# Scan: the two lower parts of the fronts as one 64-column recurrence, residues on POOL, lag of three

**Profiler page.** The page is one execution under the profiler, slowest core; times in us unless marked ns, Lnnn a source line. Parts: engine busy times, 40 slices in busy tenths (PEclk is TensorE's granted clock), DMA queues, the critical chain, the costliest instruction groups (busy, mean ns, idle before and its releaser), DMA issues.

```text
span 501.1 us, 16229 instructions; the slowest of 8 cores (493.9 to 501.1 us)
## 1 busy us (share of the span) xinstructions
PE 377.3 (75%) x6189; PEld 348.0 (69%) x6189; DVE 414.0 (83%) x1635; ACT 193.6 (39%) x617; POOL 159.4 (32%) x132
## 2 busy tenths in 40 slices
PE   0050559954979888934978888952999996999997
PEld 0050559923968877813967878822999996999996
DVE  2699978657579998796388999687999996999997
ACT  1510237632554655423454645524011776011110
POOL 3599930100244444670244444626000000000121
PEclk9995759975999999965899999965899998799999
DMA  8950000000110000010111100000000000000011
GB/s 200 272 124 0 1 1 2 0 0 14 31 33 19 21 19 21 0 22 13 26 29 26 23 20 19 2 0 1 5 6 5 5 7 3 5 5 7 20 29 27
DMA packets 8237, 13.29 MB, mean 27 GB/s; under 512 B 3408, under 2 KB 4944, under 8 KB 7872
## 3 DMA queue, kind: packets, MB, share of 16 engines
q1 hardware_dynamic: 7664, 11.22, 9.3%
q10 hardware_dynamic: 432, 0.78, 0.6%
q0 software_dynamic: 64, 0.26, 0.3%
HBM read 7.73 MB, written 0.79 MB: 17 GB/s over the span
## 4 chain that ended last, share of the span: by engine, by line
PE 50%; DVE 34%; issue 8%; ACT 5%; DMA 2%; SPq 0%; DVEq 0%; ACTq 0%
PE bank L674 23%; PE bank L533 5%; PE bank L592 4%; DVE taps L1012 3%; PE bank L610 3%; PE bank L574 3%; DVE taps L1022 3%; PE bank L619 3%; DVE xs L1107 3%; PE bank L705 3%; DMA x_rows<-in_x 2%; DVE taps L1010 2%; DVE x_rows L1175 2%; DVE zsum L1113 2%; DVE ln_stats L1118 1%
## 5 line engine op out<-in xcount | busy, mean ns | idle before, releaser
L674 PE MATMUL bank<-fronts,w_part 112*128 112x32 bf16 x4572 | 142.1, 179 | 13.4 <-DVE fronts L1285 7.9
L674 PEld LDWEIGHTS bank<-fronts,w_part 112*128 112x128 bf16 x4572 | 138.7, 97 | 16.8 <-issue 5.4
L592 PE MATMUL bank<-w_conv,taps 128*128 128x288 f32 x504 | 78.1, 302 | 0.1
L1257 DVE TENSOR_TENSOR fronts<-bank,below 112x32 f32<-112x32 f32 x512 | 74.9, 187 | 3.6 <-DVE below L1267 1.4
L592 PEld LDWEIGHTS bank<-w_conv,taps 128*128 128x128 f32 x504 | 71.3, 191 | 1.1 <-issue 0.6
L437 POOL TENSOR_TENSOR qk_lo<-qk_now,qk_hi 128x384 fp32r<-128x384 f32 x30 | 31.6, 1054 | 118.3 <-ACT v_ring L837 112.8
L533 PE MATMUL bank<-w_att,taps 128*128 128x288 f32 x224 | 43.0, 345 | 27.6 <-DVE taps L1028 27.6
L1267 DVE TENSOR_TENSOR below<-fronts 112x64 f32<-112x64 f32 x258 | 61.7, 239 | 0.3 <-DVE fronts L1251 0.3
L533 PEld LDWEIGHTS bank<-w_att,taps 128*128 128x128 f32 x224 | 37.2, 226 | 28.1 <-DVE taps L1028 15.9
L498 POOL TENSOR_TENSOR total<-total,cols_h 112x128 f32<-112x128 f32 x14 | 6.4, 456 | 139.5 <-ACT cols_h L934 139.5
L705 PE MATMUL bank<-fronts,one_part 112*128 112x128 bf16 (+3 forms) x195 | 43.1, 226 | 0.7 <-ACTq L923 0.4
(11 more groups left out here) (174 smaller groups left out, 755.5 us busy)
## 6 DMA issues: line engine op xcount, KB each, us to landing
raw_dw<-in_taps SPq DMA_DIRECT2D x2, 1296.0 KB, 11.1
taps_c<-taps SPq DMA_DIRECT2D x48, 40.0 KB, 2.0
taps_c<-taps SPq DMA_DIRECT2D x48, 36.0 KB, 2.0
out_sum<-total SPq DMA_DIRECT2D x16, 48.0 KB, 1.7
x_rows<-in_x SPq DMA_DIRECT2D x2, 288.0 KB, 7.8
raw_pw<-in_pw SPq DMA_DIRECT2D x2, 288.0 KB, 9.9
raw_dw<-in_taps_lo SPq DMA_DIRECT2D x2, 288.0 KB, 11.9
x_rows<-in_x SPq DMA_DIRECT2D x2, 256.0 KB, 8.6
```

The costliest lines, as they stand in the source:

```text
L592: pe.matmul(ps_qkv[b % 2][:, 0:3 * CQ], pass_pixels(p, o % SLOTS, b), w_conv[l][:, p, :], start=(p == 0), stop=False)
L674: mm = pe.matmul(out, w_part[part][0:SPAN, 3 * way + du, :], front[:, :, du:du + U], start=first and du == 0, stop=last and du == 2, skip_ ...
L1257: dve.tensor_tensor(fronts[0:SPAN, m, part, 1:1 + U], ps_lower[part][m % 2][0:SPAN, 0:U], below[0:SPAN, (m - LAG) % BELOWS, part - 1, :], ...
```

**Old kernel.**

- Time, median of 3 runs: 502.67 us (502.64 to 502.83)
- Profiled execution, span of its slowest core: 501.1 us (cores 493.9 to 501.1)
- Busy: PE, PEld, DVE, ACT, POOL: 75%, 69%, 83%, 39%, 32%
- Scan, first run: first front copied, first lead's add, last lead's add: 344.0, 346.2, 418.4 us
- Scan, second run: first front copied, first lead's add, last lead's add: 424.3, 424.9, 494.8 us
- Mean step of the second run, from its leads: (494.8 - 424.9) / 125: 0.56 us
- Granted TensorE clock, 440 to 490 us: 1.00

**Computes.**

```python
    def _L3_conv_ref(x, down_w, down_b, right_w, right_b, left_w, left_b):
        def step(w, b):
            def f(carry, inp):
                nxt = inp + _conv1d(carry, w, b)      # 5 taps, 48 -> 48 channels
                return (nxt, nxt)
            return f
        xs = jnp.moveaxis(x, 2, 0)
        d0 = xs[0]
        _, d_rest = jax.lax.scan(step(down_w, down_b), d0, xs[1:])
        D = jnp.concatenate([d0[None], d_rest], 0)
        seq = jnp.concatenate([D[Hh - 3::-1], D[Hh - 1:Hh]], 0)
        u0 = D[Hh - 1]
        _, u_rest = jax.lax.scan(step(down_w, down_b), u0, seq)
        U = jnp.concatenate([u0[None], u_rest], 0)[::-1]
        ws = jnp.moveaxis(jnp.moveaxis(U, 0, 2), 3, 0)
        # the same two scans over the columns, with right_w and left_w
        ...
    x = x + _L3_conv_ref(_gn(x), L3_conv_down_w, L3_conv_down_b, L3_conv_right_w, ...)
```

**Modification.** LAG goes from 2 to 3. The two lower parts get one PSUM tile with four slots of 32 columns (two steps by two parts): one late group of three matmuls of 64 columns a step, one semaphore, and one VectorE add of 64 columns. Their products with the second part of the weights are made for two steps and both parts at once (three matmuls of 128 columns every second step), those with the third part for two steps (three of 64 columns). POOL computes the residues, through a ring of 8 instead of 4, and adds its sums to the output in between. The four copies that begin the output ("total") move from POOL, ahead of the scan, to ScalarE, between the third and the sixth of the first run's sums.

```diff
 DOWN, RIGHT, LEFT = range(3)
 SWEEP = H - 1
 LAST = 2 * SWEEP
-LAG = 2
-BELOWS = 4
+LAG = 3
+GROUP_SLOTS = 2
+BELOWS = 8
 SUM = 4
 COS_SIN, COS_MINUS_SIN, COS, SIN = range(4)
 PASSES, TAPS, ATT_PASSES = 11, 9, 7
...
         LEADS = LAST
         FIRST_REST = LAG
         SECONDS, THIRDS = LAST + LAG, LAST + 2 * LAG
-        PARTED = range(SWEEP + 1, SWEEP + 5)
-        def rests_to(run_, m, part):
-            return ((SECONDS, THIRDS)[part - 1] - FIRST_REST + 1) * run_ + max(0, m - FIRST_REST + 1)
+        PARTED = range(SWEEP + 1, SWEEP + 6)
+        def rests_to(run_, m):
+            return (THIRDS - FIRST_REST + 1) * run_ + max(0, m - FIRST_REST + 1)
+        def lowers_at(m):
+            return (1, 2) if m <= SECONDS else (2,)
         def source_of(run_, n):
...
                 gain(l, FIRST_HALF)
-            pool.wait_ge(gn_ready, NORM_SCAN + 1)
-            for h in range(2):
-                for par in range(2):
-                    src = x_rows[HALF * h:HALF * h + HALF, 1:1 + HALF_ROWS, :].rearrange("p (v q) w -> p q w v", q=2)[:, par]
-                    pool.tensor_copy(total[HALF * par:HALF * par + HALF, :, U // 2 * h:U // 2 * (h + 1)], src).then_inc(total_built, 1)
-            pool.wait_ge(total_built, 4)
-            for i in range(INPUT_SUMS, LAST_ADDED):
+            def belows(run_, s):
+                at = 0 if s <= LAST else 1
+                if at == 0:
+                    pool.wait_ge(lead_ready, (LAST + 1) * run_ + s + 1)
+                wait(pool, lower_ready, rests_to(run_, s))
+                pool.tensor_tensor(below[0:SPAN, s % BELOWS, at:, :], fronts[0:SPAN, s, at:2, 1:1 + U], upper(s, at, 2 - at)[:, :, 1:1 + U], ALU.subtract).then_inc(below_ready, 1)
+            def add_to_total(i):
                 first, k = batches(1)[i]
                 pool.wait_ge(sum_read, SUMS[0] + i + 1)
                 at = slice(2 * SWEEP + 1 - first - k, 2 * SWEEP + 1 - first)
                 pool.tensor_tensor(total[0:SPAN, at, :], total[0:SPAN, at, :], cols_h[0:SPAN, at, :], ALU.add).then_inc(summed, 1)
+            for run_ in range(2):
+                if run_ == 1:
+                    pool.wait_ge(total_built, 4)
+                added = {s + PARTS + 1: i for s, i in batch_ready(run_).items() if run_ == 1 and INPUT_SUMS <= i < LAST_ADDED}
+                for s in range(SECONDS + 1):
+                    belows(run_, s)
+                    if s in added:
+                        add_to_total(added[s])
+                for s in sorted(added):
+                    if s > SECONDS:
+                        add_to_total(added[s])
         @block.tensor
         def _(pe):
...
             def rest_way(run_, m, part):
                 return way_of(run_, max(m - LAG * part, 1))
-            def rest_out(m, part):
-                return ps_lower[part][m % 2][:, 0:U].rearrange("p (n u) -> p n u", u=U)
-            def rest_early(run_, m, part):
-                if LAG + 1 <= m <= (SECONDS, THIRDS)[part - 1]:
-                    product(rest_out(m, part), 1, rest_way(run_, m, part), upper(m - 3, part - 1), True, False)
-                    if part == 2 and m >= 2 * LAG + 1:
-                        product(rest_out(m, part), 2, rest_way(run_, m, part), upper(m - 5, 0), False, False)
-                    n = m - LAG * part
-                    if n in PARTED:
-                        pe.matmul(rest_out(m, part), one_part[0:SPAN, :], upper(source_of(run_, n) + LAG * part, part)[:, :, 1:1 + U],
+            def rest_out(m, part, slots=1, parts=1):
+                t = ps_lower[(m // GROUP_SLOTS) % 2][:, 0:GROUP_SLOTS * 2 * U].rearrange("p (n q u) -> p n q u", q=2, u=U)
+                return t[:, m % GROUP_SLOTS:m % GROUP_SLOTS + slots, part - 1:part - 1 + parts]
+            def uppers(s0, part, slots=1, parts=1):
+                t = fronts[0:SPAN, s0:s0 + slots, part:part + parts, :]
+                return t.bitcast(BF16).rearrange("p s n (u two) -> p s n two u", two=2)[:, :, :, 1, :]
+            def spread_over(run_, order, m, part, slots, parts, ahead, first, last):
+                front = uppers(m - 1 - ahead, part - order, slots, parts)
+                for du in range(3):
+                    mm = pe.matmul(rest_out(m, part, slots, parts), w_part[order][0:SPAN, 3 * rest_way(run_, m, part) + du, :], front[:, :, :, du:du + U],
+                                   start=first and du == 0, stop=last and du == 2, skip_group_check=True)
+                return mm
+            def one_way(run_, slots, parts):
+                return len({rest_way(run_, m, part) for m in slots for part in parts}) == 1
+            def rest_ahead(run_, g, order):
+                parts = (1, 2) if order == 1 else (2,)
+                slots = [m for m in range(g, g + GROUP_SLOTS) if m > LAG * order and m <= THIRDS]
+                if slots and slots[-1] <= SECONDS and one_way(run_, slots, parts):
+                    spread_over(run_, order, slots[0], parts[0], len(slots), len(parts), LAG * order, order == 1, False)
+                    return
+                first = order == 1
+                for m in slots:
+                    for part in lowers_at(m):
+                        if part in parts:
+                            spread_over(run_, order, m, part, 1, 1, LAG * order, first, False)
+                            first = False
+            def rest_late(run_, m):
+                parts = lowers_at(m)
+                for part in parts:
+                    if m - LAG * part in PARTED:
+                        pe.matmul(rest_out(m, part), one_part[0:SPAN, :], uppers(source_of(run_, m - LAG * part) + LAG * part, part)[:, :, :, 1:1 + U],
                                   start=False, stop=False, skip_group_check=True)
-            def rest_late(run_, m, part):
-                product(rest_out(m, part), 0, rest_way(run_, m, part), upper(m - 1, part), m == FIRST_REST, True).then_inc(lower_done[part], 1)
+                first = m == FIRST_REST
+                if one_way(run_, [m], parts):
+                    mm = spread_over(run_, 0, m, parts[0], 1, len(parts), 0, first, True)
+                else:
+                    for part in parts:
+                        mm = spread_over(run_, 0, m, part, 1, 1, 0, False, part == 2)
+                mm.then_inc(lower_done, 1)
             def sum_part(run_, i, part):
                 first, k = batches(run_)[i]
...
                     if s < LAST:
                         product(ps_lead[:, 0:U].rearrange("p (n u) -> p n u", u=U), 0, way_of(run_, s + 1), upper(s, 0), True, True).then_inc(lead_done, 1)
                     if m >= FIRST_REST:
-                        for part in (1, 2):
-                            rest_early(run_, m, part)
-                        for part in (1, 2):
-                            wait(pe, lower_ready[part], rests_to(run_, min(s, THIRDS if part == 2 else SECONDS), part))
-                            if m <= (SECONDS, THIRDS)[part - 1]:
-                                rest_late(run_, m, part)
+                        wait(pe, lower_ready, rests_to(run_, s))
+                        rest_late(run_, m)
+                    if s % GROUP_SLOTS:
+                        rest_ahead(run_, s + 3, 1)
+                    else:
+                        rest_ahead(run_, s + 2, 2)
                     for i, part in sums.pop(s, []):
                         sum_part(run_, i, part)
-                pe.wait_ge(lower_ready[2], rests_to(run_, THIRDS, 2))
+                pe.wait_ge(lower_ready, rests_to(run_, THIRDS))
                 for s in sorted(sums):
                     for i, part in sums[s]:
                         sum_part(run_, i, part)
...
             for i, (first, k) in enumerate(batches(0)):
+                if 2 <= i < 6:
+                    h, par = divmod(i - 2, 2)
+                    src = x_rows[HALF * h:HALF * h + HALF, 1:1 + HALF_ROWS, :].rearrange("p (v q) w -> p q w v", q=2)[:, par]
+                    act.copy(total[HALF * par:HALF * par + HALF, :, U // 2 * h:U // 2 * (h + 1)], src).then_inc(total_built, 1)
                 act.wait_ge(sum_done, i + 1)
                 src = ps_sum[i % 2][:, 0:k * U].rearrange("p (n u) -> p n u", u=U)
                 if first <= SWEEP:
...
                     dve.wait_ge(sum_saved if run_ == 0 else sum_read, batch + 1 + (SUMS[0] if run_ else 0))
                 dve.tensor_tensor(fronts[0:SPAN, n, 0, 1:1 + U], ps_lead[0:SPAN, 0:U], x, ALU.add).then_inc(lead_ready, 1)
-            def rest(run_, m, part):
-                dve.wait_ge(lower_done[part], rests_to(run_, m, part))
+            def rest(run_, m):
+                part = lowers_at(m)[0]
+                at = U * (2 * (m % GROUP_SLOTS) + part - 1)
+                dve.wait_ge(lower_done, rests_to(run_, m))
                 dve.wait_ge(below_ready, (SECONDS + 1) * run_ + m - LAG + 1)
-                dve.tensor_tensor(fronts[0:SPAN, m, part, 1:1 + U], ps_lower[part][m % 2][0:SPAN, 0:U],
```

(22 more changed lines are left out.)

**Estimate beforehand.** It took the loops, no longer the vector engine's queue, to bound the scan; 9 (lower loop) - 3 (stalls) + 2.3 (lag) - 5.7 (start) made about +2.5 us, so 505 us, range 495 to 515.

**Effect.** Run time went up by 1.8%.

The changed kernel takes 511.6 us against 502.75 us: slower by 1.75%, a ratio of 1.0175 (95% interval 1.0153 to 1.0196). The profiled execution took 510.5 us; its slowest core spans 508.6 us, where the kernel before spans 501.1. One of its four runs, at 518.1 us, had one die at a lower clock, and the ratio leaves it out.

The account below looks back on a forecast made before the run.

Parts of the forecast that it names:

- VectorE would no longer bind and the loops would: In the scan: with the residue and one lower add off VectorE, its queue stops setting the pace; 0.57 us a step.
- the lead's loop: In each scan step, from the lead's add to its matmuls to the next add: claimed to stay at 0.52 us.
- The lower loop at 0.57 us a step, +9 us in the sum: In the scan, 64-column add and matmuls: 0.57 us a step against 0.535, some +9 us over two runs of 126 steps.
- the lead's 0.52 us: In the scan's start: 0.27 us from matmuls to add plus 0.25 us from add to the next matmuls, nothing in the way.
- The lower clock: TensorE in the scan's new waits: falling to its lower clock was the long side of the range, with no size given.
- The stalls, 3 us to be saved: In the scan: fewer instructions should stall less, saving about 3 us; the mean step was 0.56 us against a steady 0.535.
- The lag of three, +2.3 us: In both scan runs: a lag of three adds two steps to each, four in all, +2.3 us.
- The start, -5.7 us: At the scan's start: copies of total moved from POOL to ScalarE, three steps done some 5.7 us sooner.

**Why the prediction was right in direction and too small in size.**

The kernel became slower, 511.6 us against 502.75, because each step of the scan now waits for one loop that is 64 columns wide: the joint add of the two lower parts on VectorE, the late matmuls that read its result, and the next such add. The loop takes 0.59 us at the full clock and 0.66 at the lower one, where a step took 0.535 before. With that one recurrence put back into two of 32 columns, and the rest of the change kept, the step fell to 0.53 and the ratio to the kernel before from 1.0175 to 0.9905.

- **That VectorE would no longer bind and the loops would: right.** It had issued its four operations back to back in 0.53 us. In the changed kernel it stood idle 34.5 us ahead of the lower adds, and with the residues put back on it the step at the full clock was 0.59 us just the same: what was taken off it was worth nothing there.
- **That the lead's loop would not be the slower one: right.** The leads jitter between 0.53 and 0.68 us; the lower adds come evenly.
- **The lower loop at 0.57 us a step, +9 us in the sum: the step that failed.** The mechanism was right and the size too small. The estimate started from the lead's 0.52 us, read from the first step of the first run, where the granted clock was 0.50. With the recurrence put back into two, the lead's loop of 32 columns took 0.53 at the full clock: 0.25 from add to matmuls and 0.28 from those to the next add. In the lower loop of 64 columns these were 0.29, as estimated, and 0.30, where the estimate gave 0.28. Over 248 steps, 0.055 us more than the 0.535 of before make 13.6 us.
- **The lower clock, named only as what could make it longer: it belonged into the sum.** Some 44 steps (about 16 at the start of the first run and 28 in the second) ran there, another 0.07 us longer: 3.1 us, so the loop cost 16.7 us in all. A loop of 32 columns feels that clock less: in one stretch at the lower clock the same loop took 0.66 us with 64 columns and 0.55 with 32, and 0.08 of the difference lay between matmuls and add. The Trainium skill, "TensorE: Matmul & The Clock Gate", section "Wait — 56ns, not 53.3ns?", says that start to start a matmul takes N / 1.2 GHz at the lower clock: as an estimate from that page, three matmuls of 64 columns take about 0.08 us longer there than three of 32 (53 against 27 ns each). The trace's 0.08 us agrees. Why so many steps ran at the lower clock stays open.
- **The stalls, 3 us to be saved: right, and undersized.** Before, every 17th step or so took 0.77 to 0.85 us; the two runs lay 5.8 us above 0.535 a step. In the changed kernel the rates of 0.59 and 0.66 account for both runs within 0.3 us, so nearly all of it is gone. That made up, by luck, for a part of the loop's miss. That it is TensorE's instruction count that does it was only argued.
- **The lag of three, +2.3 us: about right.** From the last lead to the next run, and from the last lead to the end, it is 1.6 and 1.2 us more: 2.8.
- **The start, -5.7 us: right.** The four copies that begin the output were to hold it no more, and the third lead comes 5.8 us sooner. With the copies alone moved to ScalarE the kernel before took 499.9 us against 504.3 on the same chip. On POOL each copy held back VectorE's operations that read SBUF alone: a residue of 0.21 us took 1.52 and the copy of a front 1.77 instead of 0.18, while an add that reads PSUM kept its 0.19. The Trainium skill, "SBUF — State Buffer", section "SBUF: two separate sides", says that VectorE and GpSimd share one pair of ports, held for a whole instruction by whichever starts first, a GpSimd operation or a VectorE operation in a two-port mode or with two SBUF inputs, while the other waits. The trace agrees: the operations held were a copy and an operation on two SBUF tensors.

The sum was 9 - 3 + 2.3 - 5.7 (loop, stalls, lag, start), about +2.5 us. Measured on the profiled cores it is 16.7 (13.6 and 3.1) - 5.6 + 2.8 - 5.8, and -0.7 ahead of the scan: +7.4, against the spans' 7.5.

One thing more the runs show: without the wide loop the change came to 0.9905 (0.9870 to 0.9940), and the copies alone, moved in the kernel before, to 0.9897 (0.9818 to 0.9975). So the residues on POOL, the fewer matmuls and the lag of three together show no gain beside that of the copies.

**What to carry to other kernels.**

When an engine stops being the bound in a recurrence, price the loop that is left from its own two halves, at the width that it will have and at each clock that the stage runs at. Joining two independent recurrences into one wider operation saves instructions but makes the one loop longer than either was; if the engines have room for the separate instructions, two narrow loops side by side are faster (0.53 us a step against 0.59). In this trace the operation that came at an even beat belonged to the loop that bound, and a change of several parts can hide a gain (5.8 us at the start) under a larger loss.

**What the runs showed of the hardware that was not expected.**

TensorE's granted clock stayed at its lower level for long while the engine was busy. In the changed kernel it was at 1.2 GHz from 418 to 445 us, with PE busy 3.00 of each 3.00 us from 430 on; with the residues back on VectorE one core spent nearly all of the scan there, at 0.68 us a step. With the gap between the runs filled with matmuls it fell at 435 us on the slowest core, eight steps into the second run, after a stretch at the full level. The full level came back 5 to 7 us after the second run's first lead in the kernel before, with 18 matmuls of 32 columns a step, 6 to 13 us after it with the recurrence put back into two, and 12 to 30 us after it in the changed kernel. What decides it stays open.
